# Reordering the opening of a fused conditioned-mix and LoRA kernel: weight loads on one queue behind the first x tile, other work moved within four engines

### What is the reference?

```python
# x: (64, 32, 512) f32; condition: (64,) in 0..15; labeler_index: (64,) in 0..2
W0 = L0_cond_weights[condition]                    # (64, 32, 32)
x = x + einsum('bct,bcd->bdt', x, W0)              # mix of the 32 channels
base = einsum('bsi,oi->bso', x, W)                 # W (512, 512)
low = einsum('bsi,bir->bsr', x, lora_A[labeler_index])   # (512, 32) each
delta = einsum('bsr,or->bso', low, lora_B_w) * 0.5
x = x + base + delta
```

### Which lines change?

The loads of W pieces 1 and 3 leave ScalarE's queue, and all four pieces are loaded by SyncE, after x tile 0 and before x tile 1. TensorE transposes x tile 0 and spreads the ids before it transposes W pieces 1 and 0, not behind them. In the part between the opening and the loop, VectorE makes the first block-diagonal matrix ahead of the second `keep_low` and of the transposes of pair 2, and the remainder of x tile 5 only after the second `spread`; ScalarE follows that order.

```diff
@@ SyncE
             sp.dma_start(bw_sb[:], Bw.rearrange("(o p) r -> p o r", p=P)).then_inc(s_bw_in, 16)
-            sp.dma_start(w_sb[:, 0], W[0:P, :]).then_inc(s_w_in[0], 16)
             sp.dma_start(x_rows[:, 0], x_tile[0]).then_inc(s_rows_in[0], 16)
-            sp.dma_start(w_sb[:, 2], W[2 * P:3 * P, :]).then_inc(s_w_in[2], 16)
+            for o in W_ORDER:
+                sp.dma_start(w_sb[:, o], W[P * o:P * (o + 1), :]).then_inc(s_w_in[o], 16)
             sp.dma_start(x_rows[:, 1], x_tile[1]).then_inc(s_rows_in[1], 16)
@@ ScalarE
             act.dma_start(a_sb[:, 0].rearrange("p c r -> p (c r)"), A_cols[:, 0]).then_inc(s_a0_in, 16)
-            for o in (1, 3):
-                act.dma_start(w_sb[:, o], W[P * o:P * (o + 1), :]).then_inc(s_w_in[o], 16)
             act.dma_start(ids_i[:, 0], cond.unsqueeze(0)).then_inc(s_cond_in, 16)
...
             hi_kept(0)
+            hi_diag(0, 0)
             stack_low(0)
             hi_kept(1)
             split_x(4, 0, 0)
-            split_x(5, 0, 1)
-            hi_diag(0, 0)
             split_u(0, 0, p_y[0])
             split_u(1, 1, p_y[1])
             stack_low(1)
             hi_diag(1, 1)
+            split_x(5, 0, 1)
@@ VectorE
             keep_low(0)
             split_low(0)
+            spread(0, 0, used=1)
+            split_diag(0, 0)
+
+            dve.wait_ge(s_keptlo, 1)
+            keep_low(1)
+            split_low(1)
             dve.wait_ge(s_x_in[0], 16 * Q)
             transpose_x(0, 0)
-            dve.wait_ge(s_keptlo, 1)
-            keep_low(1)
             transpose_x(0, 1)
-            split_low(1)
             split_x(4, 0, 0)
-            spread(0, 0, used=1)
-            split_x(5, 0, 1)
-            split_diag(0, 0)
             split_u(0, 0, p_y[0])
             split_u(1, 1, p_y[1])
             spread(1, 1, used=1)
+            split_x(5, 0, 1)
             split_diag(1, 1)
@@ TensorE
             transpose_groups(p_y[1], a_rep).then_inc(s_aT, 1)
+            transpose_rows(0, p_low)
+            spread_ids()
             pe.wait_ge(s_diag, 1)
             transpose_w(0)
             pe.wait_ge(s_diag, 2)
             transpose_w(1)
-            transpose_rows(0, p_low)
-            spread_ids()
```

### What does the profiler show before the change?

The page is one execution under the profiler, slowest core; times in us unless marked ns, Lnnn a source line. Parts: engine busy times, 40 slices in busy tenths (PEclk is TensorE's granted clock), DMA queues, the critical chain, the costliest instruction groups (busy, mean ns, idle before and its releaser), DMA issues.

```text
span 85.9 us, 1395 instructions
## 1 busy us (share of the span) xinstructions
PE 81.6 (95%) x455; PEld 71.1 (83%) x455; DVE 54.9 (64%) x116; ACT 39.7 (46%) x80; POOL 23.2 (27%) x38
## 2 busy tenths in 40 slices
PE   5999999999999999999999999999999999999950
PEld 4597999998888888898889888988898888889940
DVE  3652899669971894489546974498349933731550
ACT  0543774208636455346335725561754274405430
POOL 5305768780467003600350017000800000000000
PEclk9999999999999999999999999999999999999999
DMA  0999992460000691791057403760340014000605
GB/s 20 292 296 364 196 207 38 128 139 8 0 12 11 225 238 36 248 236 28 0 207 208 93 0 133 203 167 0 121 138 0 0 71 174 0 8 10 235 20 224
DMA packets 12393, 10.16 MB, mean 118 GB/s; under 512 B 1508, under 2 KB 9572, under 8 KB 12388
## 3 DMA queue, kind: packets, MB, share of 16 engines
q1 hardware_dynamic: 11440, 9.24, 38.5%
q10 hardware_dynamic: 436, 0.59, 2.9%
q0 software_dynamic: 512, 0.26, 1.8%
HBM read 5.90 MB, written 4.19 MB: 117 GB/s over the span
## 4 chain that ended last, share of the span: by engine, by line
PE 88%; DMA 6%; SPq 1%; DVE 1%; issue 0%
PE p_u L590 15%; PE p_u L591 15%; PE p_u L592 15%; DMA x_rows<-in_x 6%; PE p_low L580 4%; PE p_low L576 4%; PE p_low L575 4%; PE p_u L601 4%; PE p_y L608 4%; PE p_y L607 4%; PE p_y L610 4%; PE p_y L592 2%; PE p_y L591 2%; PE p_y L590 2%; PE p_u L624 1%; PE p_u L618 1%
## 5 line engine op out<-in xcount | busy, mean ns | idle before, releaser
L254 POOL DMA_INDIRECT w_sel<-in_L_cond_weights,w_row x16 | 16.0, 997 | 32.2 <-DVE diag L502 29.3
L590 PE MATMUL p_u<-m_hi,xt_hi 128*128 128x512 f32 (+1 forms) x60 | 22.6, 377 | 0.0
L591 PE MATMUL p_u<-m_lo,xt_hi 128*128 128x512 f32 (+1 forms) x60 | 22.6, 377 | 0.0
L592 PE MATMUL p_u<-m_hi,xt_lo 128*128 128x512 f32 (+1 forms) x60 | 22.5, 375 | 0.0
L419 DVE TENSOR_TENSOR u_lo<-p_u,u_hi 128x512 fp32r<-128x512 f32 (+1 forms) x15 | 9.3, 652 | 9.9 <-ACT u_hi L316 9.8
L399 DVE STREAM_TRANSPOSE xt<-x_sb 128x512 f32<-128x512 f32 x14 | 15.3, 1099 | 0.0
L413 DVE TENSOR_TENSOR xt_lo<-xt,xt_hi 128x512 fp32r<-128x512 f32 x14 | 9.5, 678 | 7.5 <-ACT xt_hi L311 7.3
L321 ACT ACTIVATE y_sb<-p_y 128x512 f32 (+1 forms) x13 | 7.7, 592 | 12.2 <-PE p_y L610 12.2
L592 PEld LDWEIGHTS p_u<-m_hi,xt_lo 128*128 128x128 f32 x60 | 11.3, 188 | 2.1
L590 PEld LDWEIGHTS p_u<-m_hi,xt_hi 128*128 128x128 f32 x60 | 11.3, 188 | 1.9
L591 PEld LDWEIGHTS p_u<-m_lo,xt_hi 128*128 128x128 f32 x60 | 11.3, 188 | 1.8
(11 more groups left out here) (92 smaller groups left out, 123.7 us busy)
## 6 DMA issues: line engine op xcount, KB each, us to landing
x_sb<-in_x SPq DMA_DIRECT2D x28, 128.0 KB, 3.8
out<-y_sb SPq DMA_DIRECT2D x7, 512.0 KB, 3.2
w_sb<-in_L_cond_W ACTq DMA_DIRECT2D x2, 256.0 KB, 4.1
w_sb<-in_L_cond_W SPq DMA_DIRECT2D x2, 256.0 KB, 4.6
x_rows<-in_x SPq DMA_DIRECT2D x2, 256.0 KB, 5.3
out<-y_sb SPq DMA_DIRECT2D x2, 256.0 KB, 2.1
a_sb<-in_L_cond_lora_A SPq DMA_DIRECT2D x1, 256.0 KB, 6.3
w_sel<-in_L_cond_weights,w_row POOLq DMA_INDIRECT x16, 2.6
```

Source lines behind the costliest of these rows:

```text
L254: nc.gpsimd.indirect_dma_start(out=w0_sel[:, t, :], out_offset=None, in_=W0_rows, in_offset=bass.IndirectOffsetOnAxis(ap=w0_row[:, t:t + 1 ...
L590: mm(to, xt_hi[:, slot, c, rows], m_hi[:, c, cols], start=(c == 0 and half != 1), stop=False)
L591: mm(to, xt_hi[:, slot, c, rows], m_lo[:, c, cols], start=False, stop=False)
L592: mm(to, xt_lo[:, slot, c, rows], m_hi[:, c, cols], start=False, stop=False)
```

### What were the times without the change?

| what | value |
|---|---|
| time, median of 3 | 87.79 us (87.78 to 88.04) |
| profiled execution: its time, its span | 87.78 us, 85.9 us |
| TensorE matmul busy | 81.6 us (95%) |
| VectorE, ScalarE, GpSimd busy | 54.9, 39.7, 23.2 us |
| VectorE transpose of an x tile (L399) | 1099 ns |
| x remainder (L413), u remainder (L419) | 678 ns, 652 ns |
| diag remainder (L509) | 418 ns |
| ScalarE high part of x (L311), of kept (L344) | 632 ns, 418 ns |
| granted TensorE clock, all 40 slices | 9 tenths or more |

### Faster or slower?

The edit cost 1.4% of the run time.

The changed kernel takes 89.14 us (median of 6, 88.77 to 89.29) against 87.92 us for the kernel before in the same job; the ratio is 1.0144, with a 95% interval of 1.0111 to 1.0177. It is slower by about 1.3 us. Ratios and intervals compare only the executions in the fast state, while the medians take in all of them, also the two slow ones of the kernel before in this job (89.10 and 90.52 us). The profiled execution took 89.68 us, above all the timed ones, so its stalls are somewhat larger than the usual ones; its span is 87.9 us against 85.9 us.

The account below looks back on a forecast made before the run. The prediction took TensorE, busy 95% of the span, to bound the kernel. From 87.79 us it took off 0.6 us for the opening and added 0.2 us of stall, giving 87.4 us, range 86.9 to 88.1.

Parts of the forecast that it names:

- TensorE bounds the kernel, so only the start or a hole can move the time: Whole kernel: TensorE is busy 95% of the span, so the change only moves its start or puts a hole in it.
- The opening gains 0.6 us: Opening: waits for x tile 0 and the ids go, so the first main matmul comes about 0.6 us earlier.
- The new chain takes 8.0 us from the second keep, and it is a tie: VectorE before pair 2's low product: sixth x remainder ready at about 26.8 us, wanted at about 26.87 us.
- the stall, counted at 0.2 us: Low product of pair 2: TensorE waits 0.2 us for the sixth x remainder.
- The strongest way to the other side: W lands later on one queue, no opening gain; gather-delayed chain to sixth remainder holds TensorE half a microsecond: 88.3 us.

Follow-up runs that it names:

- the opening alone: The kernel before with only the loads' queue and order and TensorE's order changed; 87.73 us against 88.05 us, ratio 0.9963.
- the middle alone: The kernel before with only VectorE's and ScalarE's order between the opening and the loop changed; 89.02 us against 88.05 us, ratio 1.0119.

### Why was the prediction wrong?

**The cause.** VectorE's new order leaves it idle for 2.28 us, waiting for the gather that the first diagonal matrix needs, with the second `kept` and both transposes of pair 2 standing behind that wait, and TensorE gets its work for pair 2 1.88 us late. In the new order VectorE has little slack between 18 and 28 us: even where it waits for no gather, the remainder of x tile 5, its last piece for the low product of pair 2, is done only 0.27 us before TensorE wants it. Before the change, the time in which neither the gather nor the second low product was ready (17.7 to 19.35 us) went to a transpose for pair 2. The change moved both transposes behind, and put the first diagonal matrix in their place, whose gathered rows VectorE could use only at 20.20 us. VectorE stood idle for 2.28 us and the transposes began at 22.95 us, not at 17.72 us; TensorE stalled at the second fold (the small product that follows the second `kept`) and again at the low product of pair 2, which came 1.88 us late in the profiled execution. With the gathers of the first pair left out, and early plain loads of other rows in their place, the same order takes 0.9915 of the time of the kernel before, and with the competing x load merely held back until the gathers had landed 0.9943, and the low product is 0 and 0.07 us late; with the order of VectorE and ScalarE changed alone it is 1.0119, with the loads and TensorE's order changed alone 0.9963.

It is the idle time that costs, and not only the gather. With the second `kept` made ahead of the diagonal matrix VectorE waits 1.54 us for TensorE instead, and the time is still 1.0110 of that before; with the remainder of x tile 5 made earlier, and the wait for the gather left at 1.79 us, it is 1.0167. Over the runs in which the order puts the transposes behind and the remainder of x tile 5 last, the lateness of the low product follows VectorE's wait: 0 us late with no wait, 0.07 with 0.59, 0.96 with 1.54, 1.23 with 1.79, 1.88 with 2.28.

**TensorE bounds the kernel, so only the start or a hole can move the time.** Right: its busy time went from 81.6 to 82.3 us, and the span grew by the holes.

**The opening gains 0.6 us.** Wrong: 0.06 us in the profiled execution. The waits for x tile 0 and the ids did go (0.25 and 0.19 us), though these come to about 0.5 us with the gap behind them, and the prediction gives no reason for 0.6. What it took for granted is that the work itself would keep its length and that W would be there. In the full change the first failed: x tile 0 and the ids took 1.40 us of TensorE (5.52 to 6.92 us), against 1.01 us in their later place (6.94 to 7.95 us, 0.19 us of it the wait for the ids), since the four transposes went slower and a gap of 0.28 us followed them. The second failed in part: the W pieces land later on one queue behind x tile 0, and VectorE adds the identity to the first only at 5.82 us, and to the second at 6.88 us, where it had done the first at 4.56 us before. The profile of the full change shows no wait of TensorE for that, but its weight loads did wait, 0.4 us with the opening changed alone and 0.6 us with the early plain loads. A single profile doesn't settle so small a gain: the first main matmul came at 10.24 to 10.63 us in the six profiles with the new opening, and at 10.45 and 10.29 us in the two with the old one. The timed gain of the opening alone, 0.3 us, touches zero in its interval.

**The new chain takes 8.0 us from the second keep, and it is a tie.** This is the step that failed. The length was, if anything, put too high: 7.4 us without a wait for the gather (19.70 to 27.07 us with the plain loads). What failed is its start: the second keep (`kept` made from the low product of pair 1) was put at 18.75 us, which is its old place less the gain of the opening. That leaves out the diagonal matrix ahead of it (1.5 us, from 18.20 to 19.70 us with the plain loads) and the wait for its gather, which was named as what would push the chain and counted as nothing. The trace of the kernel before had the landing: 3.4 and 3.7 us after the issue for these two gathers, so that the second, issued at 15.91 us, was there at about 19.6 us.

```profile
15.91 1.04 POOL L254 DMA_INDIRECT w_sel<-in_L_cond_weights,w_row  x1 [0.30 <-issue]
...
DMA to landing us min/median/max: 3.4/3.5/3.7
```

Nothing had waited for them, so the rows of idle time didn't show it, and I hadn't looked the landing up. The keep came at 21.71 us, and the stall, counted at 0.2 us, was 1.88 us.

**The strongest way to the other side.** It had W land late, so that the opening gains nothing, and the gather delay the chain by half a microsecond. Right in its mechanism of the late gather, and too small: it gave 88.3 us, and 89.14 us was measured.

**Why the gather is late.** SyncE issues the x load of pair 3 at 15.47 us, between the two gathers. Where it stands between them the two land 3.1 to 4.2 us after their issue (over five profiles; for the full change the profile gives no landing, but VectorE goes on 4.1 us after the second's issue), and with it alone held back 2.5 to 2.7 us after. The Trainium skill, page "DMA: Bandwidth & Descriptors", section "Issuing engines are not separate DMA queues", says that transfers started by the scalar, sync or gpsimd engine "will ultimately run on the same 16 DMA engines and interleave with each other"; the later landing beside the x load agrees with that. The same page, section "Anatomy of one DMA — SWDGE (gpsimd) path", gives a transfer started on GpSimd a fixed cost of about 2.0 us; the 2.2 us of the quickest of the later gathers in the kernel before is near it.

**What stays open.** Whether the new opening makes the middle's loss larger: 1.0144 for both and 1.0119 for the middle alone have overlapping intervals. Nor is it shown what made the kernels with the plain loads and with the x load held back faster than the kernel before (0.9915 and 0.9943, intervals below 1): their first main matmul came at 10.47 and 10.63 us, no earlier than the 10.45 us there.

### What carries over to other kernels?

When work is moved ahead on an in-order engine, look up when its input lands, not when the engine used to read it: an input that nobody waited for has no wait in the profile, only the landing times of its own transfer. Fill a stretch in which nothing from others is ready with work whose inputs have long been there, as the transposes here, and leave the order alone if it already does so. A small gather can get through sooner if a bulk load that isn't wanted for long is issued after it: here it landed after 2.5 to 2.7 us and not 3.1 to 4.2 us, and the load, issued at 18.97 us and not at 15.47 us, was first used at 29.89 us.

### What did the runs show of the hardware that was not expected?

- The two gathers of pair 0 landed 3.1 to 4.2 us after issue with an x load issued between them, and 2.5 to 2.7 us with it held back; GpSimd's own time for the second was up to 1.45 us in the first case and 1.19 us in the second, against 0.94 us for most others.
- The same four transposes of x tile 0 were busy for 0.64 to 1.06 us in the six profiles with the new opening, 1.00 us in the full change, while the granted clock of the full change reads 1.00 in each half microsecond there. I don't know why; nothing was tried on it.
- The first matmul after the second stall of the full change was followed later than the same one without a stall: 0.22 us (29.13 to 29.35 us) against 0.11 us in the kernel before (27.31 to 27.42 us). After the stall with the order of VectorE and ScalarE changed alone it was 0.22 us too (28.40 to 28.62 us).
